# Sheaf pass: messages summed by source on TensorE; typed pass: columns and type matrices on TensorE

## What was changed

Sheaf pass: all 52 columns of source rows are gathered. The messages of 32 of the columns are added by source on TensorE: a one-hot of the low part of the source (896 wide) against the message's three bf16 pieces laid out by the high part, added up in seven PSUM regions over the whole pass. The other 20 columns are scattered as before, with one wait for all earlier scatters before every fourth. Typed pass: 36 columns are gathered as before; of 16 columns TensorE fetches the node's row and also, by a one-hot of the type, the type's matrix, and VectorE multiplies them. The shared fetch code (`find`, `take`, `build_low`) is that of the attention pass.

```diff
-SPE = 36
+SPE = 32
 SJP = J - SPE
...
-                    for j in range(J):
-                        r = j % NSUM
-                        if not (first and j < NSUM):
-
-                            pool.wait_ge(summed[k][r], i * (16 * per_table) + 16 * (j // NSUM))
+                    for j in range(SJP):
+                        if j % NSUM == 0 and not (first and j == 0):
+
+                            pool.wait_ge(summed[k], i * (16 * SJP) + 16 * j)
                             pool.sem_inc(g.gate, 1)
...
-                        if gathers is not None and j % 3 == 2 and j // 3 < SJP:
-                            gather(gathers, j // 3)
+                        if gathers is not None:
+                            for m in range(j * J // SJP, (j + 1) * J // SJP):
+                                gather(gathers, m)
...
+                def lay(a, n, fresh=False):
...
+                    for c in range(2):
+                        m = 2 * n + c
+                        dve.tensor_scalar(low_hot[n % 2][:, c, :], all_low[:, :], low[a.k][:, m:m + 1], None,
+                                          ALU.is_equal)
+                        last = dve.tensor_tensor(
+                            laid[n % 2][:, c, :, :, :],
+                            pieces[a.k][:, :, SJP + m, 0:FD].unsqueeze(2).to_broadcast([P, 3, NHI, FD]),
+                            high_hot[a.k][:, m, :].unsqueeze(1).unsqueeze(3).to_broadcast([P, 3, NHI, FD]), ALU.mult)
...
+                def put(a, n, cols, last=False):
...
+                    for c in cols:
                         for part in range(3):
                             for k in range(NLO):
-                                last = pe.matmul(found_ps[n % 2][:, c, 0:W * NHI], hot[:, k, col * P:(col + 1) * P],
-                                                 short.column(part, k), start=part == 0 and k == 0,
-                                                 stop=part == 2 and k == NLO - 1)
+                                done = pe.matmul(by_low[k // 2][:, k % 2, 0:NHI * FD],
+                                                 low_hot[n % 2][:, c, k * P:(k + 1) * P],
+                                                 laid[n % 2][:, c, part, :, :].rearrange("p h f -> p (h f)"),
+                                                 start=False,
...
+class TypedFinder(Finder):
...
+    def look(self, pe, a, n, first=False):
...
+        for c in range(2):
+            col = (n % 2) * 2 + c
+            for part in range(3):
+                last = pe.matmul(self.kind_ps[n % 2][:, c, :, :].rearrange("p o i -> p (o i)"),
+                                 hot[:, col * P:(col + 1) * P],
+                                 self.kinds[:, part, :, :].rearrange("p o i -> p (o i)"), start=part == 0,
+                                 stop=part == 2)
...
+    def apply(self, dve, o, a, n, rows_t, fresh=False):
...
+        o.link(dve.tensor_tensor(self.mapped[:, :, :, :], self.kind_ps[n % 2][:, :, :, :],
+                                 rows_t[a.k][:, j:j + 2, 0:FD].unsqueeze(2).to_broadcast([P, 2, FD, FD]), ALU.mult))
+        dve.tensor_reduce(rows_t[a.k][:, j:j + 2, 0:FD], self.mapped[:, :, :, :], AX.X, ALU.add)\
+            .then_inc(self.applied, 1)
...
             def _(pool):
-                b.gather(pool, g, table)
+                def gather(a, fresh=False):
+                    if not fresh:
+                        pool.wait_ge(rows_used, a.c - 1)
+                    pool.wait_ge(index_in[a.k], a.turn * 16 + 16)
+                    pool.sem_inc(g.gate, 1)
+                    for j in range(JG):
+                        pool.indirect_dma_start(rows_t[a.k][:, j, :], None, table, rows(index[a.k][:, j:j + 1]))\
+                            .then_inc(gathered[a.k], 16)
```

More of the change, by code:

```diff
@@ L2029, in _ @@
                     ready_to_gather(a, fresh=a.turn == 0)
-                    for j in range(SJP):
+                    for j in range(J):
                         gather(a, j)
@@ L2041, in _ @@
                 for k in range(2):
[L2042 to L2043 removed]
+                    pool.wait_ge(summed[k], 16 * SJP * (NCH // 2))
             @block.vector
@@ L2095, in fetch @@
[L2095 to L2106, removed]
+                    o.link(dve.scalar_tensor_tensor(low[k][:, :], high_in[k][:, :], -float(LOW), src_in[k][:, SJP:],
+                                                    ALU.mult, ALU.add))
@@ L2195, in find_places, with turn @@
                         .then_inc(placed[k], 1)
-                def turn(o, a, fetches=True, reflects=True, moves=True, last=False):
-                    nxt, old = a.next(), a.prev()
+                def turn(o, a, scatters=True, reflects=True, moves=True, first=False):
+                    old, older = a.prev(), a.prev().prev()
                     for n in range(SN):
-                        if fetches:
-                            fetch(o, nxt, n, last=last)
-                        if n == 0:
-                            if not fetches and moves:
-                                take(o, a, SN - 1)
-                            if moves:
-                                begin(o, a)
-                            if fetches:
-                                spread_high(o, nxt)
+                        if n < SN - 1:
+                            if scatters:
+                                lay(older, n + 1, fresh=first and n == 0)
+                        elif reflects:
+                            lay(old, 0, fresh=isinstance(old.turn, int) and old.c == 0)
+                        if n == 0 and moves:
+                            begin(o, a)
                         if reflects and 1 <= n <= 7:
@@ L2214, in turn @@
                             sum_by_dst(o, old, first=isinstance(old.turn, int) and old.turn == 0)
-                        if reflects and n == 14:
+                        if reflects and n == 12:
                             find_places(o, old)
-                        if moves and n >= 9:
-                            compare(o, a, range((n - 9) * 6, min(J, (n - 8) * 6)))
-                        if moves and n >= 6:
-                            take_v(a, n - 6)
+                        if moves and 9 <= n <= 12:
+                            compare(o, a, range((n - 9) * 6, min(SJP, (n - 8) * 6)))
+                        if moves and n >= 4:
+                            take_v(a, n - 4)
                     if moves:
+                        prepare(o, a)
                         take_v(a, NQ13 - 1)
-                build_low(At(0, 0), 0, fresh=True)
-                spread_high(o, At(0, 0))
-                for n in range(SN):
-                    fetch(o, At(0, 0), n, first=True)
-                turn(o, At(0, 0), reflects=False)
-                turn(o, At(0, 1))
-                turn(o, At(1, 0))
-                base, per = o.n, 2 * 44
-                with dve.Fori(1, NCH // 2 - 2) as i:
+                turn(o, At(0, 0), scatters=False, reflects=False)
+                turn(o, At(0, 1), scatters=False)
+                turn(o, At(1, 0), first=True)
+                base, per = o.n, 2 * 27
+                with dve.Fori(1, NCH // 2 - 1) as i:
                     o = Order(dve, dve_o, (i - 1) * per + base)
@@ L2316, in _ @@
-                for n in range(SN):
-                    find(At(0, 0), n, first=True)
-                turn(At(0, 0), reflects=False, first=True)
-                turn(At(0, 1))
+                        alike = reflects and 9 <= n <= 10
+                        if scatters:
+                            put(older, n, range(0, 1), last)
+                        if alike:
+                            if moves:
+                                pe.wait_ge(ends_copied, a.c * NQ13 + n - 1)
+                            add_alike(old, n - 9, first=isinstance(old.turn, int) and old.c == 0)
@@ new lines, in turn @@
+                        if scatters:
+                            put(older, n, range(1, 2), last)
+                        if alike and moves:
+                            pe.wait_ge(added_out, old.c * 2 + n - 8)
+                        if moves and 1 <= n <= 13:
+                            spin(a, n - 1, isinstance(a.turn, int) and a.c == 0)
+                        if moves and 2 <= n <= 14:
+                            hide(a, n - 2, isinstance(a.turn, int) and a.c == 0)
+                        if moves and 3 <= n <= 15:
+                            unhide(a, n - 3, isinstance(a.turn, int) and a.c == 0)
@@ new lines, in _ @@
+                pe.wait_ge(blank, 1)
+                for k in range(4):
+                    pe.matmul(by_low[k][:, 0:2 if 2 * k + 1 < NLO else 1, 0:NHI * FD], low_hot[0][:, 0, 0:P],
+                              laid[0][:, 0, 0:2 if 2 * k + 1 < NLO else 1, :, :].rearrange("p n h f -> p n (h f)"),
+                              start=True, stop=False)
+                turn(At(0, 0), scatters=False, reflects=False)
+                turn(At(0, 1), scatters=False)
+                turn(At(1, 0))
```

(126 more changed lines are left out.)

345 lines of the change are left out of this document (177 added, 168 removed).

## The program it belongs to

```python
# sheaf (third layer)
xs, xd = x[src], x[dst]
F_s = householder(reflection(xs, xd)); F_d = householder(reflection(xd, xs))
L_sd = -einsum('eki,ekj->eij', F_s, F_d)
coef = deg_inv_sqrt[src] * deg_inv_sqrt[dst]
msg_s = coef[:, None] * einsum('eij,ej->ei', L_sd, xd)
msg_d = coef[:, None] * einsum('eji,ej->ei', L_sd, xs)
out = relu(x - zeros_like(x).at[src].add(msg_s) - zeros_like(x).at[dst].add(msg_d))
# typed (fourth layer), 90 edge types
h_src = h[src]
e = concat([h_src @ Ws.T, he @ Ws.T, h[dst] @ Ws.T], axis=1) @ Wa.T
msg = einsum('ei,eio->eo', h_src, W_rel[rel_type]) * e
out = segment_sum(msg, dst)
```

## Where the time went without the edit

| | us |
|---|---|
| median of 3 runs | 36940.61 (36938.4 to 36958.59) |
| profiled execution | 36925.85 |
| its span | 36924.1 |
| TensorE busy | 20001.9 (54%) |
| GpSimd busy | 19525.0 (53%) |
| VectorE busy | 15512.7 (42%) |

### Its profile

How to read it: one execution, slowest core, us unless ns; L and a number is a source line. 1 busy time by engine, 2 the same in 40 slices (tenths; PEclk the granted TensorE clock), 3 DMA queues, 4 the chain that set the end, 5 groups by cost and what they waited for, 6 DMA issues and landing times. The chain is left out here.

```text
span 36924.1 us, 418371 instructions
## 1 busy us (share of the span) xinstructions
PE 20001.9 (54%) x155012; PEld 14946.6 (40%) x155012; DVE 15512.7 (42%) x40197; ACT 1454.2 (4%) x3069; POOL 19525.0 (53%) x17828
## 2 busy tenths in 40 slices
PE   0555554666665455555455555488988898100000
PEld 0444442222222344444344444488888887000000
DVE  3444444333334344444333333366666666310110
ACT  0000000000000000000000000011111111000000
POOL 2444444444443443444344444388888888477776
PEclk9777776777777677777677777799999998555555
DMA  4111111111111100010100000122322322411111
GB/s 70 36 42 39 40 40 27 26 26 25 27 26 26 22 20 18 20 20 20 21 17 17 17 17 16 21 39 36 39 35 36 39 36 32 95 19 19 19 19 16
DMA packets 1707134, 1084.78 MB, mean 29 GB/s; under 512 B 1291531, under 2 KB 1565931, under 8 KB 1672139
## 3 DMA queue, kind: packets, MB, share of 16 engines
q0 software_dynamic: 934304, 199.11, 9.3%
q1 hardware_dynamic: 661867, 435.33, 5.2%
q10 hardware_dynamic: 110016, 437.07, 3.1%
HBM read 607.13 MB, written 462.62 MB: 29 GB/s over the span
## 5 line engine op out<-in xcount | busy, mean ns | idle before, releaser
L867 PE MATMUL gat_e_found<-gat_e_parts,gat_e_lowhot 128*128 128x266 bf16 (+1 forms) x36456 | 6508.5, 330 | 4185.7 <-issue 4034.3
L940 POOL DMA_INDIRECT gat_e_rows<-att_t,gat_e_index x4712 | 4472.8, 949 | 6032.3 <-DVEq L996 4606.0
L690 POOL DMA_INDIRECT rgcn_e_rows<-rel_t,rgcn_e_index x4464 | 4235.4, 949 | 6250.6 <-DVE rgcn_e_sums L646 4805.0
L1748 PE MATMUL rgcn_e_found<-rgcn_e_parts,rgcn_e_lowhot 128*128 128x224 bf16 x41664 | 5144.6, 275 | 4406.0 <-issue 4401.9
L867 PEld LDWEIGHTS gat_e_found<-gat_e_parts,gat_e_lowhot 128*128 128x128 bf16 x36456 | 3643.3, 101 | 7050.5 <-issue 5282.5
L1748 PEld LDWEIGHTS rgcn_e_found<-rgcn_e_parts,rgcn_e_lowhot 128*128 128x128 bf16 x41664 | 4115.2, 102 | 5635.0 <-issue 5527.4
L2018 POOL DMA_INDIRECT bysrc<-sheaf_e_toadd,sheaf_e_torow x3224 | 5174.3, 1605 | 1357.5 <-issue 882.6
L2257 PE MATMUL sheaf_e_found<-sheaf_e_parts,sheaf_e_lowhot 128*128 128x238 bf16 x46872 | 5299.0, 273 | 975.4 <-issue 515.0
L2257 PEld LDWEIGHTS sheaf_e_found<-sheaf_e_parts,sheaf_e_lowhot 128*128 128x128 bf16 x46872 | 4690.9, 102 | 1429.7 <-issue 612.5
L690 POOL DMA_INDIRECT typed_e_rows<-typed_t,typed_e_index x3224 | 3431.6, 1064 | 1072.2 <-issue 1058.6
L831 DVE TENSOR_TENSOR gat_e_picked<-gat_e_found,gat_e_highhot 128x532 f32<-128x532 f32 (+1 forms) x868 | 766.3, 883 | 6112.8 <-PE gat_e_found L867 2551.7
(11 more groups left out here) (457 smaller groups left out, 16850.9 us busy)
## 6 DMA issues: line engine op xcount, KB each, us to landing
sheaf_e_allsrc<-src_d ACTq DMA_DIRECT2D x62, 1664.0 KB
sumsatt<-gat_e_sums ACTq DMA_DIRECT2D x62, 1404.0 KB
gat_e_rows<-att_t,gat_e_index POOLq DMA_INDIRECT x4712
typed_t<-typed_p_y SPq DMA_DIRECT2D x98, 765.0 KB
rgcn_e_rows<-rel_t,rgcn_e_index POOLq DMA_INDIRECT x4464
sheaf_e_low<-low_d SPq DMA_DIRECT2D x62, 1152.0 KB
sumsatt<-gat_e_sums ACTq DMA_DIRECT2D x62, 1092.0 KB
rgcn_e_low<-low_d SPq DMA_DIRECT2D x124, 512.0 KB
```

The lines of the kernel that those rows point to most:

```text
L690: pool.indirect_dma_start(self.rows[k][:, j, :], None, table, rows(self.index[k][:, j:j + 1]))\
L867: last = pe.matmul(self.found_ps[n % 2][:, c, 0:self.width * NHI], hot[:, k, col * P:(col + 1) * P], self.table.column(part, k), start=par ...
L940: pool.indirect_dma_start(rows_t[a.k][:, j, :], None, table, rows(index[a.k][:, j:j + 1]))\
L1748: last = pe.matmul(found_ps[q % 2][:, c, 0:NHI * FD], low_hot[q % 2][:, n, c * P:(c + 1) * P], short.column(part, n), start=n == 0 and par ...
```

## Forecast, written ahead of the run

It took GpSimd to bound the sheaf pass and gathers the typed pass, with TensorE crawling during gathers. Sheaf 100 us less and typed about 850 more, set-up small, gave 37,700 us, between 35,900 and 39,900.

## Timing with the edit

New time over old: 1.0186, so slower.

| | before | after |
|---|---|---|
| median, us | 36955.27 (36938.4 to 36963.36, 8 runs) | 37651.25 (37579.58 to 37683.44, 8 runs) |
| span of the profiled execution, us | 36924.1 | 37614.5 |
| TensorE busy, us | 20001.9 (54%) | 22579.3 (60%) |
| GpSimd busy, us | 19525.0 (53%) | 17591.9 (47%) |
| VectorE busy, us | 15512.7 (42%) | 16815.7 (45%) |

The kernel became slower: the ratio is 1.0186, 95% interval 1.0175 to 1.0197. GpSimd has 1933 us less to do, and the program takes 690 us more of span.

A forecast was written before the change was run, and what follows sets the result against it.

The forecast's parts named there:

- The typed step: Typed pass: TensorE crawls during the gathers, so a chunk goes from 72.6 to 86 us, about 850 us more.
- The sheaf step: Sheaf pass: 870 us less if undisturbed, but gathers in a row disturb TensorE, so only 100 us less.
- the five waits a chunk: Sheaf pass: waits for a landing, some 5 us a chunk beside GpSimd's 108 us of scatters and gathers.
- the forecast's undisturbed pass: Sheaf pass if gathers don't disturb TensorE: about 115 us a chunk, 870 us less in all.
- The other side: Sheaf and typed passes: TensorE keeps full rate, typed at 50 us a chunk; near 34,800 us; faster had chance 0.27.

## Looking back

### Why the prediction was right

**The main cause** of the 1.9% is the typed pass: with the change's typed part taken out and its sheaf part kept, the kernel took 36747.93 us where the kernel before took 36832.35 on the same chip, ratio 0.9979 (0.9969 to 0.9989), against 1.0186 for the whole change. The typed pass went from 72.6 to 83.8 us a chunk, 693 us over 62 chunks, though its gathers fell from 52 to 36. GpSimd issues those 36 in a row, one every 1.25 us, and some 7 us into that row TensorE drops from 97 matmuls in 10 us to 4 to 11. So the fetches and type matrices that the change gave to TensorE don't run beside the gathers but behind them, and GpSimd then waits for VectorE's mark, 2409 us in all. With all but four gathers a chunk left out, the chunk took 42.4 us; 42.4 + 36 x 1.25 = 87.4, nearly the 83.8 of two things that take turns.

That the row of gathers does it, and how closely they follow each other, is shown by putting time between them and changing nothing else in the kernel. With a short clear on GpSimd behind every gather (1.72 us a gather in the mean) the chunk took 61.8 us; with one longer clear behind every fourth (1.58 us) 56.8 us, and the kernel 34954.5 us where the kernel before took 36548.23, ratio 0.9569. A fulfilled wait behind every gather, which leaves the pace at 1.25 us, left the chunk at 84.4 us and the kernel at 36756.79 us on that chip. A pause made by anything but a clear was not run. What TensorE waits for in the row is not shown: the DMA engines were busy for only 0.07 to 0.12 of those stretches, the trace holds no packet of an instruction queue there, and TensorE's idle time is booked as waiting for nothing that the profile shows.

**The typed step held, one term too large.** It took the chunk as 86 us, read off the relation pass, which already gathers and fetches in this way (84.6 us a chunk), plus some for the 48 new matmuls, and so 850 us more. The pass measured 83.8 us and 693 more. The mechanism was the one named: TensorE crawls during the gathers and does its columns afterwards. What was mis-sized is the addition on top of the relation pass's time; the typed pass needs no more than that pass does.

**The sheaf step held in its sum, not in its parts, and partly by luck.** It gave 870 us if nothing disturbed TensorE, and took all but 100 as lost, without a row for how much. The pass gained 95 us by GpSimd's rows, and the kernel with the sheaf change alone 0.21%, some 77 us. Of the parts, GpSimd's own work came to 112.7 us a chunk, near the 108 forecast; but the five waits a chunk for earlier scatters to land, put at 5 us, took 24.9 + 21.0 us in all 62 chunks, 0.7 us a chunk. In their place GpSimd idles 14.3 us a chunk before scatters, mostly once, ahead of the first; by the code that is for messages, places and buffers from TensorE and VectorE. With 36 of the 52 gathers left out the chunk took 106.4 us instead of 127.6, and TensorE's idle time without a wait ahead of the sums by source fell from 6.8 to 1.3 us a chunk: the gathers hold TensorE up here too, as forecast, but that accounts for only part of the difference. The 106.4 lies under the 115 us of the forecast's undisturbed pass, so TensorE and VectorE by themselves leave room for it.

The size was luck in part. In the later group of runs the pass, with the same code, took 7399 and 7421 us, some 500 less, because GpSimd idled that much less before the scatters; there the change with a fulfilled wait behind each of the typed pass's gathers was only 0.6% slower than the kernel before, with the typed pass as slow as ever. So the gain of about 100 us belongs to the first groups of runs, and what sets it is not shown.

**The total was closer than its terms.** 37,700 against 37,651 us: the typed term was 157 us too large, and some 90 us that no term held, in the relation pass (28 us) and in small pieces elsewhere, filled more than half of that.

**The other side was real, but not for this order of instructions.** It stood at 34,800 us if TensorE kept its rate and the typed pass ran at its gathers, 50 us a chunk (36,940 less its two gains, 870 and 62 x 22.6, would be about 34,670). With a pause behind every fourth gather the typed pass took 56.8 us a chunk and the kernel 34954.5 us, where the kernel before took 36548.23 on that chip. Some 980 us of this gain is the typed pass, 72.6 - 56.8 us a chunk if it took 72.6 there too; the rest is about what the shorter sheaf pass of that group would give, though the kernel before left no trace there. What the typed pass lacks is not less work but time between gathers.

### What to carry to other kernels

Moving work from GpSimd's gathers to TensorE paid here only where TensorE could run while the gathers went out. So read TensorE's matmuls in 10 us stretches with and without gathers in the kernel that you have, before you count the two as overlapping. Where they take turns, try a little other work of GpSimd between groups of gathers; here a pause behind every fourth took 27 us off a chunk of 84. When GpSimd waits longer after it was given less to do, the chain has moved to what it disturbs.

### What the runs showed of the hardware

- Gathers of 128 rows that start every 1.25 us leave TensorE 4 to 11 matmuls in 10 us, from some 7 us into the row on; at a mean of 1.58 us with bursts of four at 1.25, it does 74 to 90 in the stretches shown, and at 1.72 us 78 to 85. In the sheaf pass 72 gathers and scatters follow one another 0.30 us apart, 112.7 / 72 = 1.57 us each in the mean, and TensorE does 76; so an unbroken row by itself doesn't stop it, as far as a scatter counts like a gather. In the old typed pass 52 gathers a chunk in an unbroken row took 72.6 / 52 = 1.40 us each.
- No backlog of DMA packets builds up in such a row. In the row shown for the kernel after (35030 to 35074 us) the packets of each gather begin 0.4 us after the next gather starts and are done within 0.95 us of that start, early in the row and late in it alike.
- The Trainium skill, on the page "Runtime: NRT & Kernel Launch", section "Instruction fetch mechanics", says that each engine's sequencer fetches its instructions through a DMA queue of its own. Fetches that stand behind the gathers' transfers would be a candidate for the idle time booked as "issue", but the trace speaks against it: between 33500 and 37000 us of the kernel after, in the typed pass, it holds no packet of an instruction queue, where between 24500 and 30500, in the sheaf pass, it holds 550.
- GpSimd's clearing slowed one of VectorE's operations. The one-hot compare of the typed pass, first in the kernel after, then with a clear behind every gather:

```profile
L811 DVE TENSOR_SCALAR typed_e_lowhot<-typed_e_low,whole_lowf 128x512 bf16<-128x512 f16 x1127 | 321.9, 359 | 0.0
```

```profile
L811 DVE TENSOR_SCALAR typed_e_lowhot<-typed_e_low,whole_lowf 128x512 bf16<-128x512 f16 x987 | 448.6, 522 | 0.0
```

  359 ns became 522; with waits alone it stayed at 356. The mean mixes two kinds: with the clears, a compare beside a gather alone took some 334 ns, one that met a clear 685 or more. The Trainium skill's page "SBUF — State Buffer", section "🔬 SBUF: two separate sides", has VectorE, for some of its operations, and GpSimd share one pair of ports, which one of them holds for a whole instruction; the trace agrees in that compares that met a clear took twice as long.
- The same kernel before took 36955, 36832 and 36548 us in the three groups of runs, 1.1% apart, which is more than half of the effect studied. Only ratios within a group are compared here.
